# A two-layer sandwich block on eight cores: waits, banks and buffers of the last stage, the layout of attention's output, and the order of a middle stage

### What does this kernel compute?

```python
# attention: xn = x/|x| * sqrt(D) * gamma; q, k, v = xn @ w_qkv.T (8 heads of 128), causal softmax, out @ w_out.T
x = x + layernorm(attention(layernorm(x), gamma0, w_qkv0, w_out0))
x = x + layernorm(int8_product(layernorm(x), rhs))     # rows and columns scaled by absmax/127, rounded
x = x + layernorm(attention(layernorm(x), gamma1, w_qkv1, w_out1))
x = x + layernorm(ffn(layernorm(x)))

def ffn(x):                                            # weights: 4 bits with scales, plus a rank 32 term
    h = x
    for blk in range(3):
        y = linear(h, 2 * blk)                         # 1024 x 1024, with bias
        y = gelu(layernorm(y) * g[blk] + b[blk])
        h = linear(y, 2 * blk + 1) + h
    return h
```

### What was edited?

In the last stage the waits for a whole item's results ahead of a product become waits for each chunk j of 128 in its first group; the product groups use six PSUM banks in place of three where the final product does not hold them; odd groups keep two of their four output tiles in the memory of a dead `hT` (`zh`), and the conditions on output tiles follow. The weights W4 and W5 and the bias row are loaded at the start of the last stage and not at that of the projection. The memory layout of attention's output becomes [16, 128, H, 256], so that a load of 256 rows has 4 KB per partition and a store has pieces of 512 bytes. In `between` the transposes of the normalised rows stand behind the second `f0`, the first head's second part stands ahead of `quantised`, and the orders of ScalarE and VectorE follow.

```diff
@@ -309,6 +309,9 @@
                   for i in range(6)]
         at = [("KQ", 0), ("KQ", 8192), ("KQ", 16384), ("KQ", 24576), ("WQ", 0), ("WQ", 8192), ("WK", 0), ("WK", 8192)]
         self.hT = [P(f"hT{i}", [128, 8, 512], BF16, *at[i]) for i in range(8)]
+
+        self.zh = {f: [P(f"zh{f}_{t}", [128, 1024], F32, at[f - 1][0], at[f - 1][1] + 4096 * t) for t in range(2)]
+                   for f in range(1, 8, 2)}
         self.yS = [P(f"yS{i}", [128, 8, 512], BF16, "WK", 16384 + 8192 * i) for i in range(2)]
         self.sqb = [P(f"sqb{i}", [128, 512], BF16, "WK", 32768 + 1024 * i) for i in range(4)]
         self.rs = [P(f"rs{i}", [128, 512], F32, "WK", 36864 + 2048 * i) for i in range(2)]
@@ -351,6 +354,12 @@
     def turned(self, b):
 
         return self.ps[:, b, :].bitcast(BF16)
+
+    def out(self, f, t):
+
+        if f % 2 == 0:
+            return self.zf[t][:]
+        return self.zh[f][t][:] if t < 2 else self.zf[t - 2][:]
 
     def res(self, st, t):
 
@@ -568,14 +577,15 @@
         if i - 3 in QEND:
             hq = QEND[i - 3]
             e.wait_ge(S.on, 64 * l + hq + 1)
-            e.dma_start(out=heads[hq // 8, :, 512 * (hq % 8):512 * (hq % 8) + 512], in_=M.ot[hq % 2][:]).then_inc(od[hq % 2], 16)
+            e.dma_start(out=heads[2 * (hq % 8):2 * (hq % 8) + 2, :, hq // 8, :].rearrange("r p t -> p r t"),
+                        in_=M.ot[hq % 2][:].rearrange("p (r t) -> p r t", r=2)).then_inc(od[hq % 2], 16)
 
 
 def load_heads(e, M, S, io, l, R):
 
     n = 16 * l + R
     need(e, S.zm, 2 * (n - 1))
-    e.dma_start(out=M.ao[R % 2][:], in_=io[f"ao{l}"].rearrange("h p t -> p h t")[:, :, 256 * R:256 * R + 256]).then_inc(
+    e.dma_start(out=M.ao[R % 2][:], in_=io[f"ao{l}"][R]).then_inc(
         (S.ap0, S.ap1)[R % 2], 16)
 
 
@@ -630,9 +640,6 @@
     load(2)
     load(3)
     load(4)
-    for n in (4, 5):
-        e.dma_start(out=M.W[n][:], in_=io["wfold"][n].rearrange("(a p) o -> p a o", p=128)).then_inc((S.Wd4, S.Wd5)[n - 4], 16)
-    e.dma_start(out=M.bbc[:], in_=io["brows"][5:6, :].broadcast_to([128, D])).then_inc(S.bbd, 16)
     for t in range(32):
         e.wait_ge(S.x1, 32 + t + 1)
         e.dma_start(out=io["xr"][tile_rows(t), :], in_=M.x3[t % 5][:]).then_inc(xo[t % 5], 16)
@@ -651,6 +658,9 @@
         need(e, out[n % 2], 16 * (n // 2))
         e.dma_start(out=M.xf[n % 2][:], in_=io["xr"][tile_rows(n), :]).then_inc(xf[n % 2], 16)
 
+    for n in (4, 5):
+        e.dma_start(out=M.W[n][:], in_=io["wfold"][n].rearrange("(a p) o -> p a o", p=128)).then_inc((S.Wd4, S.Wd5)[n - 4], 16)
+    e.dma_start(out=M.bbc[:], in_=io["brows"][5:6, :].broadcast_to([128, D])).then_inc(S.bbd, 16)
     load(0)
     load(1)
     for n in range(32):
@@ -949,16 +959,16 @@
             f0(2 * R - 4)
         if R < 16:
             pe_project(e, M, S, 0, 2 * R + 1)
+        if 2 <= R < 18:
+            f0(2 * R - 3)
         if 3 <= R < 19:
             for t in (2 * R - 6, 2 * R - 5):
                 need(e, S.te, min(t + 3, 32))
                 pe_turn(e, M, S, 32 + t, M.xn[t % 2])
-        if 2 <= R < 18:
-            f0(2 * R - 3)
+        first_head(R, 1)
         if 1 <= R < 17:
             quantised(2 * R - 2)
             quantised(2 * R - 1)
-        first_head(R, 1)
     for a in range(4):
         pe_first_bound(e, M, S, 1, a)
 
@@ -999,6 +1009,12 @@
     return 8 * sum(1 for x in range(n) if last_item(x)[2] < 5)
 
 
+def y_bank(y):
+
+    p = y % 80
+    return (4, 5, 6, 0, 1, 2)[p % 6] if p < 72 else 4 + p % 3
+
+
 Y_OWNER = []
 for _n in range(48):
     if last_item(_n)[2] < 5:
@@ -1006,6 +1022,8 @@
         _o = first_ordinal(_n) if _f else second_ordinal(_n)
         Y_OWNER += [(_f, 8 * _o + _oc + 1) for _oc in range(8)]
 
+Y_BEFORE = [max([x for x in range(y // 80 * 80 - 8, y) if x >= 0 and y_bank(x) == y_bank(y)], default=None) for y in range(len(Y_OWNER))]
+
 
 def pe_last(e, M, S):
     def stats(m, oc):
@@ -1014,6 +1032,13 @@
         if oc == 0:
             need(e, S.yln, m)
         mm(e, M.bank(7), M.mean128[:], M.sqb[oc % 4][:], oc == 0, oc == 7).then_inc(S.yst)
+
+    def ready(n, k, j):
+
+        if k in (2, 4):
+            e.wait_ge(S.de, 8 * second_ordinal(n - 2) + j + 1)
+        if k % 2 == 1:
+            e.wait_ge(S.yg, 8 * first_ordinal(n - 2) + j + 1)
 
     W = (S.Wd0, S.Wd1, S.Wd2, S.Wd3, S.Wd4, S.Wd5)
     e.wait_ge(S.ue, 96)
@@ -1024,26 +1049,30 @@
         behind = last_item(n - 1)[2] % 2 == 0 if n else False
         before = first_ordinal(n - 1) if behind else 0
         e.wait_ge(W[k], 16)
-        if k in (2, 4):
-            e.wait_ge(S.de, 8 * (second_ordinal(n - 2) + 1))
-        if k % 2 == 1:
-            e.wait_ge(S.yg, 8 * (first_ordinal(n - 2) + 1))
         for oc in range(8):
             if k < 5:
                 y = y_groups(n) + oc
-                if y >= 3:
-                    first, count = Y_OWNER[y - 3]
+                if Y_BEFORE[y] is not None:
+                    first, count = Y_OWNER[Y_BEFORE[y]]
                     e.wait_ge(S.ae if first else S.de, count)
+                elif y >= 80:
+                    e.wait_ge(S.fz, 8 * (y // 80))
                 src = M.hT[g] if k % 2 == 0 else M.yS[s]
                 for j in range(NF):
-                    inst = mm(e, M.bank(4 + y % 3), M.W[k][:, j, tile_rows(oc)], src[:, j, :], j == 0, j == NF - 1)
+                    if oc == 0:
+                        ready(n, k, j)
+                    inst = mm(e, M.bank(y_bank(y)), M.W[k][:, j, tile_rows(oc)], src[:, j, :], j == 0, j == NF - 1)
                 inst.then_inc(S.yy)
             else:
                 tile, half = 4 * g + oc // 2, oc % 2
                 if half == 0:
                     need(e, S.fz, tile - 1)
+                if oc == 0 and s == 0:
+                    e.wait_ge(S.ae, 8 * (first_ordinal(n - 2) + 1))
                 out = M.bank(2 * (tile % 2) + half)
                 for j in range(NF):
+                    if oc == 0:
+                        ready(n, k, j)
                     mm(e, out, M.yS[s][:, j, tile_rows(oc // 2)], M.W[k][:, j, 512 * half:512 * half + 512], j == 0, False)
                 for j in range(4):
                     inst = mm(e, out[:, tile_rows(j)], M.hT[g][:, 4 * half + j, tile_rows(oc // 2)], M.ident[:], False, j == 3)
@@ -1178,20 +1207,20 @@
             e.activation(M.st("sd3", a - 6, 2), M.st("v3", a - 6, 2), AF.Sqrt).then_inc(S.m2)
         if R < 16:
             act_project(e, M, S, squares, 0, a)
+        first_head(R, 0)
+        if R < 16:
+            residual(a)
         if 3 <= R < 19:
             for t in (a - 6, a - 5):
                 e.wait_ge(S.x2, 32 + t + 1)
                 squares(e, M.x1[t % 8][:], M.st("ss4", t), S.o2, 32 + t + 1)
-        first_head(R, 0)
-        if R < 16:
-            residual(a)
-        if 3 <= R < 19:
             act_roots(e, M, S, 1, R - 3)
         if 2 <= R < 18:
             product(a - 4)
         if R < 16:
             act_project(e, M, S, squares, 0, a + 1)
             residual(a + 1)
+        first_head(R, 1)
         if 1 <= R < 17:
             for t in (a - 2, a - 1):
                 e.wait_ge(S.tp, t + 1)
@@ -1248,7 +1276,7 @@
 
         c = 4 * (f % 2)
         e.wait_ge(S.ft, f + 1)
-        e.activation(M.zf[t][:], M.zf[t][:], AF.Identity, bias=M.st("nm3", c + t), scale=M.st("r3", c + t)).then_inc(S.fi)
+        e.activation(M.out(f, t), M.out(f, t), AF.Identity, bias=M.st("nm3", c + t), scale=M.st("r3", c + t)).then_inc(S.fi)
 
     behind_at = {2: (0, 1), 3: (2,), 4: (3, 4), 5: (5, 6), 6: (7,)}
     projection_done(e, S)
@@ -1260,7 +1288,7 @@
             if k in (0, 2, 4):
                 y = y_groups(n) + oc
                 e.wait_ge(S.yy, y + 1)
-                e.activation(M.yS[s][:, oc, :], M.bank(4 + y % 3), AF.Identity, bias=M.bcol[:, k, oc:oc + 1]).then_inc(S.ae)
+                e.activation(M.yS[s][:, oc, :], M.bank(y_bank(y)), AF.Identity, bias=M.bcol[:, k, oc:oc + 1]).then_inc(S.ae)
             if final and oc == 1:
                 finish_root(last_item(n - 1)[0])
             if final and 2 <= oc < 6:
@@ -1273,7 +1301,7 @@
         if k == 5:
             for t in range(4):
                 e.wait_ge(S.fz, 4 * g + t + 1)
-                squares(e, M.zf[t][:], M.st("ssz", 4 * (g % 2) + t), S.fsq, 4 * g + t + 1)
+                squares(e, M.out(g, t), M.st("ssz", 4 * (g % 2) + t), S.fsq, 4 * g + t + 1)
 
 
 
@@ -1626,16 +1654,17 @@
             product(a - 4)
         if 3 <= R < 19:
             dve_coefficients(e, M, S, own, 1, R - 3)
+        nm, tm = M.st("nm2", a, 2), M.st("tm2", a, 2)
+        if R < 16:
+            dve_project(e, M, S, own, 0, a + 1)
+            e.wait_ge(S.x1, a + 2)
+            at(e.tensor_scalar(nm, M.st("sx1", a, 2), -1.0 / D, None, ALU.mult), S.dv, own.n).then_inc(S.nm)
+        if 2 <= R < 18:
+            product(a - 3)
+        if 3 <= R < 19:
             dve_turned(e, M, S, 1, 32 + a - 6)
             dve_turned(e, M, S, 1, 32 + a - 5)
         if R < 16:
```

(23 more changed lines are left out.)

### Where does the old version spend its time?

One profiled execution on the slowest core, in us unless ns is written; L12 is line 12 of the kernel. 1 busy time (PEld: TensorE's weight loads), 2 busy tenths in 40 slices (PEclk: granted clock), 3 DMA queues, 4 the chain that ended last, 5 costly groups with the idle time before them and its releaser, 6 DMA issues.

```text
span 3662.9 us, 55172 instructions; the slowest of 8 cores (3638.7 to 3662.9 us)
## 1 busy us (share of the span) xinstructions
PE 3139.9 (86%) x17501; PEld 1445.4 (39%) x17840; DVE 1634.3 (45%) x3034; ACT 2103.7 (57%) x2701; POOL 670.9 (18%) x729
## 2 busy tenths in 40 slices
PE   5899999999886888688988988998667999989895
PEld 3444444344332444334434434433233444444442
DVE  8433332333543666554444444434244444444442
ACT  4566666666684555455656566678433555555635
POOL 3312211211201333321121121121011001020202
PEclk9999999999998899899999999999888999999998
DMA  7100100000343333142243233225564002020202
GB/s 220 53 18 16 34 21 13 28 21 21 85 73 115 105 116 110 47 111 85 78 104 84 75 97 81 71 79 159 167 215 155 1 19 74 1 92 1 92 1 81
DMA packets 182674, 276.40 MB, mean 75 GB/s; under 512 B 25600, under 2 KB 124032, under 8 KB 182400
## 3 DMA queue, kind: packets, MB, share of 16 engines
q1 hardware_dynamic: 182400, 272.85, 24.8%
HBM read 191.00 MB, written 81.79 MB: 74 GB/s over the span
## 4 chain that ended last, share of the span: by engine, by line
PE 60%; DVE 12%; issue 11%; ACT 8%; DMA 5%; POOL 2%; SPq 1%; DVEq 0%; POOLq 0%; ACTq 0%; another core or an unknown queue 0%
PE ps L684 59%; DMA ao<-ao 2%; ACT junk L424 2%; ACT pf L1138 1%; POOL xn L1743 1%; DMA out<-xf 1%; DVE kT L1452 1%; ACT yS L1237 1%; ACT lr L1127 1%; DVE hi L1519 1%; ACT lr L1128 1%; DMA rst<-woutT 1%; ACT pd L1144 1%; PE ps L692 1%; ACT yS L1263 1%
## 5 line engine op out<-in xcount | busy, mean ns | idle before, releaser
L1138 ACT ACTIVATE pf<-ps,negM 128x1024 bf16<-128x1024 f32 x896 | 978.6, 1111 | 502.7 <-PE ps L684 473.7
L684 PE MATMUL ps<-qT,kT 128*128 128x512 bf16 (+3 forms) x2207 | 631.2, 365 | 31.0 <-ACT pf L1138 13.3
L684 PE MATMUL ps<-xnT,wqk 128*128 128x512 bf16 x1990 | 582.0, 380 | 80.6 <-DVE kT L1452 35.2
L684 PE MATMUL ps<-pf,v 128*128 128x512 bf16 x1734 | 523.5, 381 | 4.0 <-issue 1.0
L684 PE MATMUL ps<-hT,W 128*128 128x512 bf16 x1508 | 356.8, 383 | 26.3 <-ACT yS L1263 23.2
L684 PE MATMUL ps<-wout,ao 128*128 128x512 bf16 x993 | 252.4, 409 | 94.0 <-DMA ao<-ao 75.2
L684 PEld LDWEIGHTS ps<-qT,kT 128*128 128x128 bf16 x2304 | 190.3, 98 | 339.6 <-issue 208.6
L684 PEld LDWEIGHTS ps<-xnT,wqk 128*128 128x128 bf16 x2048 | 188.9, 98 | 325.0 <-issue 141.1
L684 PE MATMUL ps<-wv,xnT 128*128 128x256 bf16 x2048 | 281.9, 275 | 22.3 <-DVE kq L1428 6.5
L1773 POOL TENSOR_SCALAR_AFFINE_SELECT pd<-pd 128x256 bf16<-128x256 bf16 x256 | 113.8, 445 | 914.9 <-ACT pd L1144 911.8
L1263 ACT ACTIVATE yS<-ps,bcol 128x512 bf16<-128x512 f32 x192 | 129.7, 679 | 248.7 <-PE ps L684 247.5
(11 more groups left out here) (175 smaller groups left out, 3976.4 us busy)
## 6 DMA issues: line engine op xcount, KB each, us to landing
xr<-x SPq DMA_DIRECT2D x64, 512.0 KB, 3.2
qw<-qwT SPq DMA_DIRECT2D x48, 512.0 KB, 4.8
sc<-scT SPq DMA_DIRECT2D x384, 64.0 KB, 3.7
stage<-wqkvT SPq DMA_DIRECT2D x40, 512.0 KB, 4.2
xp<-x SPq DMA_DIRECT2D x32, 512.0 KB, 5.9
ao<-ot SPq DMA_DIRECT2D x128, 128.0 KB, 2.1
ao<-ao SPq DMA_DIRECT2D x32, 512.0 KB, 7.4
x<-x SPq DMA_DIRECT2D x32, 512.0 KB, 4.2
```

Of the source, the lines that this page charges most:

```text
L684: return e.matmul(out, lhs, rhs, start=start, stop=stop, skip_group_check=True)
L1138: e.activation(M.pf[f % RF][:], M.pair(b), AF.Exp, bias=bias, scale=SCALE)._wait_ge(S.sm, n + 1).then_inc(S.ex)
```

### How long did it take before?

| | |
|---|---|
| median of 3 runs | 3679.63 us (3661.87 to 3951.59) |
| profiled execution | 3664.45 us, span 3662.9 us |
| TensorE busy | 3139.9 us, 86% |
| ScalarE, VectorE, GpSimd busy | 57%, 45%, 18% |
| 1115 to 1620 us (between): TensorE busy, granted clock | 398.01 of 505 us, 0.89 |
| 2590 to 2825 us (projection) | 150.00 of 235 us, 0.85; DMA share 0.62 |
| 2825 to 3663 us (last stage) | 740.58 of 838 us, 0.96; DMA share 0.12 |
| DMA of 512 KB to landing | ao from memory 7.4 us, x tiles 4.2 us |

### What did the forecast say?

With TensorE busy 86% of the span, waits ahead of it were taken as the bound; 32, 36 and 40 us make 108 off 3664, about 3556, raised to 3570 us for new waits, range 3525 to 3615 in 8 of 10 cases.

### Did it help?

New time over old: 0.9727, so faster.

The changed kernel takes 3569.16 us (median of all four runs) against 3671.21 us for the kernel before (also four), and the ratio of the undisturbed runs is 0.9727 with a 95% interval of 0.9683 to 0.977. The profiled execution took 3565.32 us, span 3563.8 us, TensorE busy 3131.8 us of it, which is 88%.

The account below looks back on a forecast made before the run.

Parts of the forecast that it names:

- its three terms: Savings forecast by stage: middle stage 32 us, projection 36 us, last stage 40 us; sum 108 us.
- a discount of 14 us for new waits: New waits on VectorE and ScalarE, whose order also changed, were to move the total from about 3556 to 3570 us.
- Middle stage, 32 us forecast: Between the attentions, moving f0 and the first-head group opens a loop and fills a wait: 2 us in 16 rounds.
- The feared new wait: Middle stage: the product's result, needed by TensorE earlier, becomes the new wait; rounds stay at 23.9 us or grow by 2.
- The strongest way to no gain: Middle-stage rounds do not shorten, projection falls back on its normalisation; last stage alone leaves 3640 us, or 3670 with longer rounds.
- Projection, 36 us forecast: Projection: 4 KB rows for ao save 3.5 us eight times, 28 us; moving W4, W5 and bbc loads saves some 8.
- the step that failed: Projection: ao loads in 512-byte rows take 8.0 to 8.1 us; 4 KB rows save 3.5 us eight times, 28 us.
- The comparison value of 4.2 us: Projection: the landing time of other 512 KB loads, set against 8.0 to 8.1 us for the load of ao.
- The second term: Projection: some 8 us saved because loads of W4, W5 and bbc no longer stand ahead of the first rows.
- Last stage, 40 us forecast: Last stage: chunk waits and six banks take two thirds of gelu and bank-copy waits, 32 us; output buffers perhaps 8 us.

### Why was the prediction right in its total, and where it was wrong?

The forecast was 3570 us, with 3525 to 3615 us; measured were 3569.16 us. That it came within 1 us is luck: one of its three terms was three times too large, the two others were too small, and a discount of 14 us for new waits was set against their sum.

- **Main cause.** TensorE had to wait less for other engines in the middle and the last stage, and between the waits it kept its higher clock for more of the time. The new order of the middle stage, alone on the old kernel, took that stage from 441.2 to 405.6 us; the last stage's parts, alone on the old kernel, took that one from 841.2 to 795.5 us. These two make 81.3 us of the 95.0 us that the three stages lost.
- **Middle stage, 32 us forecast, 37.2 us measured.** The reading was that the second f0 (the int8 product of the second tile of a round) stood behind transposes which wait for xn, itself fed by the f0 of the round before. This was right: with the transposes put back ahead of it, TensorE waited 65.2 us for xn again, and the stage took 449.2 us instead of 404.0. What was missing is the other half: with the loop open but the first head's products of 1.9 us back behind the quantised tiles, the stage took 428.8 us, as TensorE then waits 2.25 us for VectorE's copies of the transposes. Opening the loop without that move leaves a third of the gain (12.4 us less than in the old kernel, of which the shorter loads of attention's output make some 3), and that move without the open loop costs 8.0 us. That the head's part moved was mentioned, with no price of its own. The new places of ScalarE's squares and of the rows' mean, which VectorE now takes earlier, were not tried alone.
- **A large part of the middle stage's gain is clock, which the 32 us did not hold.** The 32 us were 2 us of filled wait in each of 16 rounds, with no wait in its place. A round became 2.4 us shorter, and waits give only part of it: on core 0 the stage is 40.1 us shorter, all its waits fell by 23.6 us, and TensorE was busy 17.5 us less with the same work, as the clock over the stage rose from 0.88 to 0.95.
- **The feared new wait came and was paid for.** The second f0 now waits for the product of the first, 34.0 us in total, yet rounds fell from 23.9 to 21.5 us. The strongest way to no gain, rounds that stay at 23.9 us, did not happen.
- **Projection, 36 us forecast, 11.6 us measured: the step that failed.** It took the 8 us of the load of attention's output for the cost of its 512-byte rows and counted 3.5 us off for each of eight loads. With rows of 4 KB these loads still take 7.2 to 8.7 us on the chain, and with 512-byte rows the same load took only 3.9 us in the middle stage of the old kernel, where only two transfers were issued in the 4 us ahead of it. In the projection four transfers of 512 KB are issued 0.7 to 2.3 us ahead of it; five transfers at the measured 292 GB/s are 9.0 us, an estimate. The layout alone brought 5.0 us in this stage and 3.2 us in the middle one. The comparison value of 4.2 us was that of other tiles, with other traffic. The second term, 8 us for the loads of weights moved out of the way, was about right: putting them back cost 6.3 us.
- **Last stage, 40 us forecast, 46.2 us measured, with one part far too small.** The waits by chunk and the six banks were to give 32 us together; going back to waits for a whole item cost 31.0 us, and going back to three banks 2.5 us, no more than the scatter: TensorE then waits 18.0 us for the copies of the banks in place of 5.1 us, but 10.5 us less for gelu and the squares. The output tiles were to give 8 us, as the final tiles were taken to be bound by the two xf buffers; going back to four output tiles cost 22.9 us, and the wait for them came back with 15.6 us. The three costs add up to 56.4 us, more than the 46.2 us of all parts together, so they overlap.
- **The clock was left out of the sum.** In the last stage the list of waits shrank by 33.7 us (65.6 to 31.9 us) and the stage by 44.7 us on the profiled cores; the other 11 us go with a granted clock of 0.98 for 0.96.

### What carries over to other kernels?

A wait is priced by what it removes from the chain and by the clock behind it; a wait that moves to the next semaphore, as with the banks, is worth next to nothing. Before a transfer's time is put down to the size of its rows, look at what was issued in the few microseconds ahead of it, and take the comparison value from the same tile where less stands ahead of it. When an order is changed to open a loop, follow the round to the next wait, and see what work can fill it.

### What did the runs show of the hardware that was not expected?

Short waits in a dense stretch went with a lower granted clock of TensorE. In the middle stage, with one wait of 2.25 us in each round ahead of the quantised transposes, the clock from 1240 to 1400 us was 0.93, that is, part of it at 1.2 GHz, and 16 products of 256 columns took 3.02 us; with 0.51 us there it was 1.00, all at 2.4 GHz, and they took 1.91 us. In the kernel before, eight transposes behind a wait of 4.09 us for xn took 0.61 us and the next eight, after 0.57 us more of waiting, 1.01 us. Waits of about 2 us do not always do it: in the changed kernel one round, from 1204 to 1216 us, had waits of 2.57 and 2.25 us and kept 1.00. In the last stage, waits for whole items made the list of waits 16.3 us longer and the clock 0.95 in place of 0.98, and the stage lost 31.7 us on that core. The Trainium skill, "TensorE: Matmul & The Clock Gate", section "A second HAM failure mode: psum-queue depth-cycling", describes a kernel that cycles through PSUM banks and whose frequent short idles between groups of matmuls make the clock swing between its two levels. The traces here agree on the short idles, with 0.93 against 1.00, though here they are waits for other engines. Whether the same waits placed elsewhere in a round would leave the clock alone was not tried.

Short rows cost a transfer little here. On core 0 of the kernel before, the load of 512 KB in 512-byte rows landed in 3.9 us in the middle stage, with two transfers issued in the 4 us ahead of it, and in the projection, with four, it took about 8 us on the chain; with rows of 4 KB it was 7.2 to 8.7 us there. What stood ahead of the load went with some 4 us, the length of its rows with under 1 us.
